# A two-layer cross-attention block on eight cores: new order and new engines for the set-up of its first stage

## Chip, cores and metric

The kernel runs on all 8 cores of one Trainium2 chip. The metric is the device time in microseconds of the slowest core. The batch of 32 sequences is cut over the cores, 4 sequences of 64 tokens each, and the cores don't talk to each other. The median of three runs before the change is 218.72 us (217.56 to 219.32).

## What is computed

Two blocks run one after the other on `x` (32 x 64 x 256) with a context of the same shape. The first is a decoder layer with 16 heads of 16 columns, the second has 16 heads of 128 columns and appends one bias key and one bias value to each head. All is fp32.

```python
# block 0 (heads of 16 columns)
ln_out = layernorm(hidden_states, ln1_s, ln1_b)
q, k, v = jnp.split(ln_out @ w_qkv + b_qkv, 3, axis=-1)
ctx = merge_heads(attention(q, k, v, ltor_mask))     # scores * mask - 10000 * (1 - mask), softmax
x = hidden_states + ctx @ w_ao + b_ao
ln_out = layernorm(x, ln2_s, ln2_b)
q = ln_out @ w_q + b_q
k, v = jnp.split(encoder_states @ w_kv + b_kv, 2, axis=-1)
x = x + merge_heads(attention(q, k, v, cross_mask)) @ w_co + b_co
x = x + gelu(layernorm(x, ln3_s, ln3_b) @ w1 + b1) @ w2 + b2
# block 1 (heads of 128 columns), twice, with wk1/wv1 and wk2/wv2 on the context
h = _layer_norm(x, ln1_scale, ln1_offset)
kh, vh = heads of kv_in @ wk + bk and kv_in @ wv + bv, each with bias_k / bias_v appended
x = res + softmax(qh @ kh / sqrt(128)) @ vh @ wo + bo
# then layer norm and a gelu MLP of 1024 columns
```

## The kernel before

Everything of one core stays on chip: `x` as two tiles of 128 tokens, the context transposed in `c`, K and V of the wide block in `kT` and `v`. Each fp32 product of a weight is made of three products of fp32r halves: `three_halves` (L254) multiplies high by high, high by low and low by high. So each weight unit (128 x 1024, the first two 128 x 512) goes through the same steps. SP loads it into one of 5 `stage` buffers (L431), ACT copies it to `ring_hi` (L539), and then DVE (L670, units in `LO_BY_DVE`) or GpSimd (L494) subtracts to get `ring_lo`. A `stage` buffer is free once its low half is done. 9 ring slots hold the units for PE.

One list, `STEPS`, sets the order of all engines. It is built by `layer_steps` and by tables that place further steps before a given one: `SPLITS_BEFORE` (the splits of units, in order of use), `FILLS_BEFORE` (K and V products of the wide block, which depend only on the context, and serve as filling), `SINGLES_BEFORE` and `WARM_BEFORE` (products without a use, which keep PE busy). Each engine walks the list in order and executes its share of each step; semaphores tie them together, and an engine never skips ahead. The steps of the first stage are: `stats` and `z` of norm 0 (DVE L641 to L677, power on GpSimd L504), `turn` (PE transposes z, ACT writes `hT_hi` L552, DVE `fill` L688 and `hT_lo` L693), `K0` and `Q0` for two parts (PE products, DVE writes `k0` L703, ACT writes `q0` L560), then per quad `S0` (scores, masks on DVE L729 and L731), `E0` (peak and shift on DVE, exponential on ACT), `T0` (PE transposes, ACT `probsT` L579), `O0` and `ctx0`, and at last `out0` and `add` (DVE L809, the residual and the start of norm 1). PE's fills rotate over three banks, and a fill waits until the engine that reads the bank's former content is done.

Set-up of constants stands in the same list: `set_up` (bias masks of q, DVE L661), `mask` (`masked`, L658) and `bias_keys` (`bk_rel`, L665) on DVE, the difference of the value biases on GpSimd (L507). That difference is stored to `bv_scratch` in DRAM and loaded back as rows in all partitions (`bv_rel`, L439), 256 KB for each two head pairs. `rows` holds bias rows used by V0, by the residual and at the norms' ends. SP issues all DMAs from one queue, in the order of its program, and a wait of SP stops all loads behind it.

Of the kernel before, what the change touches and what calls it, by code (L numbers as in the profile page):

```python
# [26 lines left out]
P = 128  # L27
# [3 lines left out]
T = B * SEQ  # L31
# [31 lines left out]
BV_SLOTS = 4  # L63

# [16 lines left out]
ROW_PARTS = ((0, 2), (2, 4), (4, 8))  # L81
# [37 lines left out]
def placed(steps, items, before):  # L119
# [34 lines left out]
    ("turn", 0): 2, ("K0", SELF, 0): 1, ("E0", SELF, 0): 2, ("E0", SELF, 1): 1, ("T0", SELF, 1): 1, ("O0", SELF, 1): 1, ("T0", SELF, 3): 1,  # L154
# [6 lines left out]
LO_BY_DVE = {("self", "k"), ("self", "q"), ("kv", 8), ("w2", 0, 0), ("kv", 9), ("kv", 11), ("qo", 12)}  # L161

SINGLES_BEFORE = {
    ("split_c",): ("Q0", SELF, 0), ("K0", CROSS, 0): ("ctx0", SELF, 1), ("K0", CROSS, 1): ("ctx0", SELF, 1), ("V0", SELF): ("T0", SELF, 0),
# [4 lines left out]
    ("turn", 0): 10, ("K0", SELF, 0): 3, ("turn", 5): 23, ("up", 1, 0): 9,  # L169
# [89 lines left out]
def build(nc, dram, out):  # L259
    with ExitStack() as ctx:  # L260
# [16 lines left out]
        power = sb("power", [P, NT])  # L277
        stage = [sb(f"stage_{n}", [P, UNIT]) for n in range(STAGES)]
# [4 lines left out]
        stats, mv, rstd = sb("stats", [P, NT, 6]), sb("mv", [P, NT, 2]), sb("rstd", [P, NT])  # L283
# [37 lines left out]
        c_loaded, masks_loaded, y_stored = sem("c_loaded"), sem("masks_loaded"), sem("y_stored")  # L321
        rows_loaded = [sem(f"rows_{n}_loaded") for n in range(len(ROW_PARTS))]
        bv_loaded, bv_ready, bv_stored = sem("bv_loaded"), sem("bv_ready"), sem("bv_stored")
        bv_rel_loaded = [sem(f"bv_rel_{n}_loaded") for n in range(BV_SLOTS)]
        unit_loaded = [sem(f"unit_{n}_loaded") for n in range(STAGES)]
        constants = {("V0", SELF): "v0 ones", ("mask",): "masked", ("bias_keys",): "bk", ("set_up",): "bias masks"}
        set_up = signal("set_up", ["power"] + [constants[st] for st in STEPS if st in constants])
# [7 lines left out]
        eps_done, rstd_done = signal("eps_done", each(named("stats"), NT)), signal("rstd_done", each(named("stats"), NT))  # L335
# [89 lines left out]
        def _(sp):  # L425
# [7 lines left out]
            def load_bias_rows(chunk):  # L433

                if chunk >= BV_SLOTS:

                    sp.wait_ge(dve_took.sem, dve_took.after(("V", (chunk - BV_SLOTS + 1) * BV_CHUNK - 1)))
                n = BV_CHUNK * 2 * HD1
                sp.dma_start(bv_rel[chunk % BV_SLOTS][:, :], dram["bv_scratch"][chunk * n:(chunk + 1) * n].partition_broadcast(P))\  # L439
                    .then_inc(bv_rel_loaded[chunk % BV_SLOTS], DMA)  # L440

# [45 lines left out]
        def _(pool):  # L487
            def step(st):
# [9 lines left out]
                elif kind == "stats":  # L498
# [3 lines left out]
                    for t in range(NT):  # L502
                        pool.wait_ge(eps_done.sem, eps_done.after(st + (t,)))
                        pool.tensor_tensor(rstd[:, t:t + 1], rstd[:, t:t + 1], power[:, t:t + 1], ALU.pow).then_inc(rstd_done.sem, 1)  # L504
                    if key[0] == 0:
                        pool.wait_ge(bv_loaded, DMA)
                        pool.tensor_tensor(bv_raw[:, 0, :], bv_raw[:, 0, :], bv_raw[:, 1, :], ALU.subtract).then_inc(bv_ready, 1)  # L507
                elif st == ("ctx0", SELF, 0):

                    pool.wait_ge(rows_loaded[0], DMA)  # L510
# [17 lines left out]
        def _(act):  # L528
            def step(st):
# [53 lines left out]
                elif kind in ("K", "Q"):  # L583
# [3 lines left out]
                    if st == named("K")[0]:  # L587
                        act.wait_ge(set_up.sem, set_up.after("bk"))
# [40 lines left out]
        def _(dve):  # L629
# [4 lines left out]
            def moments(n, add):  # L634
# [12 lines left out]
                def add_eps(t):  # L647
                    dve.wait_ge(mv_done.sem, mv_done.after(st + (t,)))
                    dve.tensor_scalar(rstd[:, t:t + 1], mv[:, t, 1:2], EPS, None, ALU.add).then_inc(eps_done.sem, 1)

                for move, t in ((add, 0), (spread, 0), (add, 1), (gather, 0), (add_eps, 0), (spread, 1), (gather, 1), (add_eps, 1)):
                    move(t)

            def step(st):
                kind, key = st[0], st[1:]
                if kind == "mask":
                    dve.wait_ge(masks_loaded, DMA)
# [480 lines left out]
```

## Time and profile before

| | |
|---|---|
| median of 3 runs | 218.72 us (217.56 to 219.32) |
| the profiled execution | 218.39 us |
| its slowest core's span (core 5) | 216.4 us |
| PE, DVE, ACT, POOL busy | 196.7, 143.2, 135.3, 104.3 us |
| HBM read | 27.09 MB, 127 GB/s over the span |

The span runs from the first to the last instruction of a core. All times in rows are from the start of the span. In the column of TensorE's granted clock, 1.00 is also shown for the stretch before the first recorded change of a core, so the spacing of products says more there.

### The profile page before, as it was taken

To read this page: it belongs to the slowest core of one execution; us is meant where nothing else is said; L and a number is where in the kernel's file an instruction comes from. 1 tells how busy PE (TensorE), PEld (TensorE's weight loads), DVE (VectorE), ACT (ScalarE), POOL (GpSimd) and SP (SyncE) were. 2 spreads that over 40 slices of the span, in tenths; PEclk is the share of its full clock that TensorE was granted. 3 is DMA by queue.
4 is the path that set the end of the run, shared out by engine and by line. 5 is a ranking of instruction groups with operands and counts; after the bars stand their busy time and mean duration, and the time that the engine had idled before them with its cause. 6 is when DMAs were issued, how large, how long until landed. Compare 5 with 4: busy or idle time off the path is not lost.

```text
span 216.4 us, 4324 instructions; the slowest of 8 cores (212.5 to 216.4 us)
## 1 busy us (share of the span) xinstructions
PE 196.7 (91%) x1677; PEld 184.1 (85%) x1677; DVE 143.2 (66%) x327; ACT 135.3 (63%) x271; POOL 104.3 (48%) x62
## 2 busy tenths in 40 slices
PE   1597979899979989999999999999999999988994
PEld 1586969888969879998899999997989999877993
DVE  2568974876988778997566556529377656546781
ACT  2356787045676648945778787696547977750830
POOL 2356669921340764599017462478920458316400
PEclk9999996999999999999999999999999999999999
DMA  4993999990202652667403335314673050000001
GB/s 91 227 269 63 244 351 227 215 364 14 97 22 78 183 216 61 222 197 263 126 3 142 105 114 180 92 33 170 196 192 100 3 185 14 0 0 3 2 0 48
DMA packets 9444, 27.65 MB, mean 128 GB/s; under 512 B 1040, under 2 KB 2256, under 8 KB 9424
## 3 DMA queue, kind: packets, MB, share of 16 engines
q1 hardware_dynamic: 9424, 27.38, 42.4%
q8 instruction: 13, 0.21, 0.4%
q14 instruction: 7, 0.06, 0.1%
HBM read 27.09 MB, written 0.28 MB: 127 GB/s over the span
## 4 chain that ended last, share of the span: by engine, by line
PE 64%; DVE 11%; POOL 8%; ACT 8%; DMA 3%; issue 3%; SPq 1%; DVEq 0%; ACTq 0%
PE fill L254 32%; PE acc L254 13%; PE C L1005 7%; POOL ring_lo L494 6%; PE S L984 4%; DMA stage<-in_w_units 3%; PE S L912 3%; ACT ring_hi L539 2%; PE PT L922 2%; PE PT L994 2%; DVE z L677 1%; POOL rstd L504 1%; PE C L934 1%; DVE stats L641 1%; DVE acc L809 1%
## 5 line engine op out<-in xcount | busy, mean ns | idle before, releaser
L494 POOL TENSOR_TENSOR ring_lo<-stage,ring_hi 128x1024 fp32r<-128x1024 f32 x38 | 92.1, 2436 | 88.7 <-ACT ring_hi L539 88.7
L539 ACT ACTIVATE ring_hi<-stage 128x1024 fp32r<-128x1024 f32 (+1 forms) x45 | 45.9, 1042 | 7.4 <-DMA stage<-in_w_units 7.3
L254 PE MATMUL fill<-hT_hi,ring_hi 128*128 128x256 f32 x108 | 33.3, 311 | 3.3 <-ACT hT_hi L552 2.7
L254 PE MATMUL fill<-hT_hi,ring_lo 128*128 128x256 f32 x108 | 31.2, 292 | 0.0
L254 PE MATMUL fill<-hT_lo,ring_hi 128*128 128x256 f32 x108 | 29.8, 294 | 0.0
L790 DVE SCALAR_TENSOR_TENSOR ctxT_lo<-C,small_sb,ctxT_hi 128x256 fp32r<-128x256 f32 x32 | 14.0, 480 | 19.0 <-ACT ctxT_hi L613 19.0
L254 PEld LDWEIGHTS fill<-hT_hi,ring_hi 128*128 128x128 f32 x108 | 21.5, 199 | 5.4 <-issue 2.6
L592 ACT ACTIVATE kT_early<-fill,bk_rel 128x256 f32<-128x256 f32 x28 | 11.8, 472 | 19.7 <-PE fill L254 19.7
L254 PEld LDWEIGHTS fill<-hT_hi,ring_lo 128*128 128x128 f32 x108 | 21.7, 201 | 0.0
L254 PE MATMUL fill<-ring_hi,c_hi 128*128 128x256 f32 x68 | 21.1, 310 | 0.5 <-DVE k L703 0.5
L254 PE MATMUL fill<-c_hi,ring_hi 128*128 128x256 f32 x68 | 20.1, 296 | 1.2 <-issue 0.9
L254 PEld LDWEIGHTS fill<-hT_lo,ring_hi 128*128 128x128 f32 x108 | 20.9, 201 | 0.2
L254 PE MATMUL acc<-ring_hi,ctxT_hi 128*128 128x256 f32 x72 | 19.8, 297 | 0.0
L254 PE MATMUL fill<-ring_lo,c_hi 128*128 128x256 f32 x68 | 19.7, 290 | 0.0
L254 PE MATMUL fill<-ring_hi,c_lo 128*128 128x256 f32 x68 | 19.7, 290 | 0.0
L254 PE MATMUL fill<-c_lo,ring_hi 128*128 128x256 f32 x68 | 19.2, 283 | 0.0
L254 PE MATMUL fill<-c_hi,ring_lo 128*128 128x256 f32 x68 | 19.2, 282 | 0.0
L254 PE MATMUL acc<-ring_lo,ctxT_hi 128*128 128x256 f32 x72 | 18.5, 280 | 0.0
L1005 PE MATMUL C<-blocks,v 128*128 128x128 f32 x128 | 17.1, 277 | 1.2 <-ACT blocks L607 1.1
L1005 PEld LDWEIGHTS C<-blocks,v 128*128 128x128 f32 x128 | 15.6, 191 | 1.8 <-ACT blocks L607 1.8
L594 ACT ACTIVATE q<-fill,small_sb 128x256 f32<-128x256 f32 x32 | 13.4, 470 | 5.1 <-PE fill L254 5.1
L607 ACT ACTIVATE blocks<-PT 64x256 f32<-64x256 f32 x32 | 12.0, 376 | 5.7 <-PE PT L994 5.5
(106 smaller groups left out, 478.8 us busy)
## 6 DMA issues: line engine op xcount, KB each, us to landing
stage<-in_w_units SPq DMA_DIRECT2D x43, 512.0 KB, 4.0
bv_rel<-bv_scratch SPq DMA_DIRECT2D x8, 256.0 KB, 7.2
stage<-in_w_units SPq DMA_DIRECT2D x2, 256.0 KB, 6.8
rows_sb<-in_rows SPq DMA_DIRECT2D x2, 256.0 KB, 10.1
rows_sb<-in_rows SPq DMA_DIRECT2D x1, 512.0 KB, 11.9
x_sb<-in_x SPq DMA_DIRECT2D x1, 256.0 KB, 3.5
heads<-in_cT SPq DMA_DIRECT2D x1, 256.0 KB, 7.9
out<-x_sb SPq DMA_DIRECT2D x2, 128.0 KB, 1.8
```

Of the source, the lines that this page charges most:

```text
L254: done = pe.matmul(out, weights(a, part), moving(b, part), start=(first and n == 0), stop=(last and n == len(products) - 1))
L494: pool.tensor_tensor(lo[:, 0:n_w], raw(key[0])[:, 0:n_w], hi[:, 0:n_w].bitcast(F32), ALU.subtract).then_inc(unit_lo[False].sem, 1)
L539: act.activation(unit(u)[0][:, 0:n_w], raw(u)[:, 0:n_w], ACT.Copy).then_inc(unit_hi.sem, 1)
L592: last = act.activation(dst[:, odd, :, 0:SEQ], by_seq(src), ACT.Identity, bias=bk_rel[:, 2 * g + odd:2 * g + odd + 1])
L594: last = act.activation(dst[:, odd, :], src, ACT.Identity, bias=col("bq1", 2 * g + odd))
L607: last = act.activation(blocks[g % 2][part, :, :, part].rearrange("p e t q -> p t e q"), pt[part, :, :, :], ACT.Copy)
L790: dve.scalar_tensor_tensor(ctxT[g % CTX_SLOTS][1][:, odd, :], C[:, odd * T:(odd + 1) * T], col("xv1", 2 * g + odd), ctxT[g % CTX_SLOTS][0] ...
L912: last = pe.matmul(by_seq(s_bank(st)[:, b * T:(b + 1) * T]), q0[:, part, own, :, :].rearrange("p e q -> p (e q)"), k0[:, part, :, own * SE ...
L922: last = pe.transpose(PT[:, i * P:(i + 1) * P], scores[j][:, i * P:(i + 1) * P], const("ident"))
L984: last = pe.matmul(s_bank(st)[odd * SEQ:(odd + 1) * SEQ, b * KEYS:(b + 1) * KEYS], q[g % Q_SLOTS][:, odd, tok], kT[g % KV_SLOTS][:, odd, b ...
L994: last = pe.transpose(PT[:, first:first + P], probs[g % 2][:, t * P:(t + 1) * P], const("ident"))
L1005: last = pe.matmul(C[:, first:first + P], v[g % KV_SLOTS][:, t, odd * HD1:(odd + 1) * HD1], blocks[g % 2][:, odd, t, :], start=True, stop= ...
```

## The change

- The bias differences are stored in 16 copies, and each 8 partitions read their own copy.
- The masks are loaded in two parts (self, cross), the rows in parts of 1, 3 and 4 instead of 2, 2 and 4, `x` and the context with one contiguous run per partition. The order of SP's loads is new.
- GpSimd makes `masked` (in two parts) and `bk_rel`, and the low half of the unit of Q, which DVE made before.
- In the norms the addition of eps is gone. A third group in `stats` with count 0 and a sum of squares of D x EPS makes `bn_aggr` give variance plus eps.
- PE's products without a use multiply a tile of ones, filled by DVE's first instruction, where they transposed `ident` after its load. They are plain fp32 products, so two passes each. There are 13 + 6 + 2 in the first stage instead of 10 + 3 turns of one pass, and 12 + 5 at the end instead of 23 + 9.
- In `STEPS`, `set_up` moves before the first turn. The split of the unit `("self","vo")` moves from before the first `K0` to before the first `S0`, the split of the context from before the first `Q0` to behind that.

```diff
-ROW_PARTS = ((0, 2), (2, 4), (4, 8))
+ROW_PARTS = ((0, 1), (1, 4), (4, 8))
...
-    s = norm_steps(0) + [("set_up",)] + [(kind, SELF, p) for p in range(KD) for kind in ("K0", "Q0")] + [("mask",), ("bias_keys",)]
+    s = norm_steps(0)[:2] + [("set_up",)] + norm_steps(0)[2:] + [("mask", SELF)] + [(kind, SELF, p) for p in range(KD) for kind in ("K0", "Q0")]
     s += narrow_steps(SELF)
-    s += norm_steps(1) + [("Q0", CROSS, p) for p in range(KD)]
+    s += [("mask", CROSS)] + norm_steps(1) + [("Q0", CROSS, p) for p in range(KD)]
...
-    ("turn", 0): 2, ("K0", SELF, 0): 1, ("E0", SELF, 0): 2, ("E0", SELF, 1): 1, ("T0", SELF, 1): 1, ("O0", SELF, 1): 1, ("T0", SELF, 3): 1,
+    ("turn", 0): 2, ("S0", SELF, 0): 1, ("E0", SELF, 0): 2, ("E0", SELF, 1): 1, ("T0", SELF, 1): 1, ("O0", SELF, 1): 1, ("T0", SELF, 3): 1,
...
-LO_BY_DVE = {("self", "k"), ("self", "q"), ("kv", 8), ("w2", 0, 0), ("kv", 9), ("kv", 11), ("qo", 12)}
+LO_BY_DVE = {("self", "k"), ("kv", 8), ("w2", 0, 0), ("kv", 9), ("kv", 11), ("qo", 12)}
...
-    ("split_c",): ("Q0", SELF, 0), ("K0", CROSS, 0): ("ctx0", SELF, 1), ("K0", CROSS, 1): ("ctx0", SELF, 1), ("V0", SELF): ("T0", SELF, 0),
+    ("split_c",): ("E0", SELF, 0), ("bias_keys",): ("S0", SELF, 1), ("K0", CROSS, 0): ("ctx0", SELF, 1), ("K0", CROSS, 1): ("ctx0", SELF, 1), ("V0", SELF): ("T0", SELF, 0),
...
-    ("turn", 0): 10, ("K0", SELF, 0): 3, ("turn", 5): 23, ("up", 1, 0): 9,
+    ("turn", 0): 13, ("K0", SELF, 0): 6, ("S0", SELF, 0): 2, ("turn", 5): 12, ("up", 1, 0): 5,
...
                     if st == named("K")[0]:
-                        act.wait_ge(set_up.sem, set_up.after("bk"))
+                        act.wait_ge(set_up_by_pool.sem, set_up_by_pool.after(("bias_keys",)))
...
-                def add_eps(t):
-                    dve.wait_ge(mv_done.sem, mv_done.after(st + (t,)))
-                    dve.tensor_scalar(rstd[:, t:t + 1], mv[:, t, 1:2], EPS, None, ALU.add).then_inc(eps_done.sem, 1)
-
-                for move, t in ((add, 0), (spread, 0), (add, 1), (gather, 0), (add_eps, 0), (spread, 1), (gather, 1), (add_eps, 1)):
+                for move, t in ((add, 0), (spread, 0), (add, 1), (gather, 0), (spread, 1), (gather, 1)):
...
+            dve.memset(warm[:, :], 1.0).then_inc(set_up.sem, 1)
             dve.memset(power[:, :], -0.5).then_inc(set_up.sem, 1)
+            dve.memset(stats[:, :, 6:8], 0.0)
+            dve.memset(stats[:, :, 8], D * EPS).then_inc(set_up.sem, 1)
...
-                        pe.transpose(PT[:, 0:P], const("ident"), const("ident"))
+                        pe.matmul(PT[:, 0:P], warm[:, :], warm[:, :], start=True, stop=True)
...
-    dram["bv_scratch"] = nc.dram_tensor("bv_scratch", (LAYERS * NH * HD1,), F32, kind="Internal").ap()
+    dram["bv_scratch"] = nc.dram_tensor("bv_scratch", (COPIES, LAYERS * NH * HD1), F32, kind="Internal").ap()
```

SP's new order of issue: x, small, unit 0, bias values, unit 1, self mask, unit 2, context, unit 3, then (after GpSimd's difference) the store of 16 copies, rows part 0, late small, units 4 and 5, then (after the store has landed) the first bias rows, unit 6, rows part 1, unit 7, bias rows 1, unit 8, cross masks, unit 9. Before, the store stood behind rows and small, unit 5 behind the wait for the store, and the masks between units 2 and 3.

GpSimd's own order, from its first power (norm 0) to the addition of the bias row to x (`x_sb<-x_sb,rows_sb`). Before:

```order
L504 TENSOR_TENSOR rstd<-rstd,power 128x1 x2
L507 TENSOR_TENSOR bv_raw<-bv_raw 32x128
L494 TENSOR_TENSOR ring_lo<-stage,ring_hi 128x1024
L497 TENSOR_TENSOR c_lo<-heads,c_hi 128x512
L494 TENSOR_TENSOR ring_lo<-stage,ring_hi 128x1024 x5
L512 TENSOR_TENSOR x_sb<-x_sb,rows_sb 128x512
```

The same stretch of GpSimd's order after the change:

```order
L515 TENSOR_TENSOR rstd<-mv,power 128x1 x2
L518 TENSOR_TENSOR bv_raw<-bv_raw 32x128
L505 TENSOR_TENSOR ring_lo<-stage,ring_hi 128x512
L523 TENSOR_SCALAR masked<-masks 128x64
L505 TENSOR_TENSOR ring_lo<-stage,ring_hi 128x1024
L508 TENSOR_TENSOR c_lo<-heads,c_hi 128x512
L505 TENSOR_TENSOR ring_lo<-stage,ring_hi 128x1024 x2
L526 TENSOR_TENSOR bk_rel<-small_sb 128x32
L505 TENSOR_TENSOR ring_lo<-stage,ring_hi 128x1024 x3
L531 TENSOR_TENSOR x_sb<-x_sb,rows_sb 128x512
```

Q's low half (128x512) and the self mask come in ahead of the unit `("self","vo")`, and `bk_rel` stands behind the low halves of the first two K/V units.

ACT's order from the splits of the two first units to the first K (`kT_early`) and the first turned scores. Before:

```order
L539 ACTIVATE ring_hi<-stage 128x512 x2
L552 ACTIVATE hT_hi<-fill,small_sb 128x256 x2
L539 ACTIVATE ring_hi<-stage 128x1024
L542 ACTIVATE c_hi<-heads 128x512
L560 ACTIVATE q<-fill,bq_par,small_sb 128x4x64 x4
L539 ACTIVATE ring_hi<-stage 128x1024 x2
L569 ACTIVATE scores<-S 128x2x4x64
L592 ACTIVATE kT_early<-fill,bk_rel 128x4x64 x2
L579 ACTIVATE probsT<-PT 128x512
```

The same stretch of ACT's order after the change:

```order
L558 ACTIVATE ring_hi<-stage 128x512 x2
L571 ACTIVATE hT_hi<-fill,small_sb 128x256 x2
L579 ACTIVATE q<-fill,bq_par,small_sb 128x4x64 x4
L558 ACTIVATE ring_hi<-stage 128x1024
L561 ACTIVATE c_hi<-heads 128x512
L558 ACTIVATE ring_hi<-stage 128x1024 x2
L588 ACTIVATE scores<-S 128x2x4x64
L611 ACTIVATE kT_early<-fill,bk_rel 128x4x64 x2
L598 ACTIVATE probsT<-PT 128x512
```

The splits of the unit `("self","vo")` and of the context have moved behind all four activations of Q.

## Rows read from the trace of the kernel before

**Rows 1.** Spans of three cores (us) and their mean granted clock

```profile
core 2: 212.5 us, clock 0.992
...
core 5: 216.4 us, clock 0.992
...
core 7: 214.7 us, clock 0.992
```

**Rows 2.** Timeline of DVE, first residual addition, on core 2 and core 7

```profile
39.88 0.43 DVE L809 TENSOR_TENSOR acc<-acc,x_sb 128x256 f32<-128x256 f32 x1 [0.72 <-PE acc L254]
...
42.01 0.43 DVE L809 TENSOR_TENSOR acc<-acc,x_sb 128x256 f32<-128x256 f32 x1 [0.72 <-PE acc L254]
```

**Rows 3.** Chain of waits, core 5: start, us, what

```profile
11.89 5.07 PE fill L254 x22
...
21.50 1.66 PE fill L254 x12
...
23.60 0.86 PE S L912 x4
24.47 1.43 PE fill L254 x12
...
34.80 2.56 PE fill L254 x12
...
43.73 0.44 DVE acc L809
```

**Rows 4.** Timeline of ACT, core 5: start, us, instruction [idle before <-releaser]

```profile
9.36 0.63 ACT L539 ACTIVATE ring_hi<-stage 128x512 fp32r<-128x512 f32 x1 [0.54 <-DMA stage<-in_w_units]
...
11.27 0.56 ACT L552 ACTIVATE hT_hi<-fill,small_sb 128x256 fp32r<-128x256 f32 x1 [0.83 <-DVE fill L688]
...
16.98 1.02 ACT L560 ACTIVATE q<-fill,bq_par,small_sb 128x256 f32<-128x256 f32 x2 [1.48 <-PE fill L254]
...
23.20 0.84 ACT L592 ACTIVATE kT_early<-fill,bk_rel 128x256 f32<-128x256 f32 x2 [1.78 <-PE fill L254]
...
27.22 0.60 ACT L579 ACTIVATE probsT<-PT 128x512 f32<-128x512 f32 x1 [0.22 <-PE PT L922]
28.65 0.84 ACT L592 ACTIVATE kT_early<-fill,bk_rel 128x256 f32<-128x256 f32 x2 [0.83 <-PE fill L254]
...
33.17 0.60 ACT L569 ACTIVATE scores<-S 128x512 f32<-128x512 f32 x1 [0.60 <-DVE S L740]
```

**Rows 5.** Timeline of GpSimd (POOL), core 5

```profile
13.55 2.38 POOL L494 TENSOR_TENSOR ring_lo<-stage,ring_hi 128x1024 fp32r<-128x1024 f32 x1 [2.53 <-ACT ring_hi L539]
15.88 1.28 POOL L497 TENSOR_TENSOR c_lo<-heads,c_hi 128x512 fp32r<-128x512 f32 x1
19.03 4.73 POOL L494 TENSOR_TENSOR ring_lo<-stage,ring_hi 128x1024 fp32r<-128x1024 f32 x2 [1.86 <-ACT ring_hi L539]
```

**Rows 6.** Timeline of PE's weight loads, core 5, the turns without a use

```profile
4.50 2.00 PEld L872 LDWEIGHTS PT<-small_sb 128*128 128x128 f32 x10 [4.50 <-DMA small_sb<-in_small]
```

**Rows 7.** Timeline of ACT, core 2, second pair of Q

```profile
13.21 1.02 ACT L560 ACTIVATE q<-fill,bq_par,small_sb 128x256 f32<-128x256 f32 x2 [0.56 <-PE fill L254]
```

**Rows 8.** Stretches of core 7: busy us (xcount) of PE, PEld, DVE, ACT, POOL; clock; DMA

```profile
8.50:11.80 3.30, 0.47 (x2) 0.30 (x2) 1.94 (x4) 1.15 (x3) 0.45 (x1) 1.00 1.02 325
11.90:15.20 3.30, 2.85 (x13) 2.85 (x14) 2.30 (x5) 2.23 (x4) 1.07 (x1) 0.50 1.01 192
```

**Rows 9.** Timeline of ACT, core 7, high half of Q's weights

```profile
9.82 0.63 ACT L539 ACTIVATE ring_hi<-stage 128x512 fp32r<-128x512 f32 x1 [1.42 <-DMA stage<-in_w_units]
```

**Rows 10.** Timeline of DVE, core 5: `bk_rel`, and norm 4

```profile
17.27 0.18 DVE L665 TENSOR_TENSOR bk_rel<-small_sb 128x32 f32<-128x32 f32 x1
...
147.32 0.15 DVE L649 TENSOR_SCALAR rstd<-mv 128x1 f32<-128x1 f32 x1
...
147.85 0.18 DVE L645 BATCH_NORM_AGGREGATE mv<-stats 128x2 f32<-128x6 f32 x1
148.07 0.15 DVE L649 TENSOR_SCALAR rstd<-mv 128x1 f32<-128x1 f32 x1
```

More of the change, by code:

```diff
@@ L63 @@
 BV_SLOTS = 4
+COPIES = 16
 SMALL, n_small = {}, 0
@@ L320, in build @@
         x_loaded, small_loaded, late_small_loaded = sem("x_loaded"), sem("small_loaded"), sem("late_small_loaded")
-        c_loaded, masks_loaded, y_stored = sem("c_loaded"), sem("masks_loaded"), sem("y_stored")
+        c_loaded, y_stored = sem("c_loaded"), sem("y_stored")
+        masks_loaded = [sem(f"masks_{n}_loaded") for n in range(2)]
         rows_loaded = [sem(f"rows_{n}_loaded") for n in range(len(ROW_PARTS))]
-        bv_loaded, bv_ready, bv_stored = sem("bv_loaded"), sem("bv_ready"), sem("bv_stored")
+        bv_loaded, bv_stored = sem("bv_loaded"), sem("bv_stored")
         bv_rel_loaded = [sem(f"bv_rel_{n}_loaded") for n in range(BV_SLOTS)]
         unit_loaded = [sem(f"unit_{n}_loaded") for n in range(STAGES)]
-        constants = {("V0", SELF): "v0 ones", ("mask",): "masked", ("bias_keys",): "bk", ("set_up",): "bias masks"}
-        set_up = signal("set_up", ["power"] + [constants[st] for st in STEPS if st in constants])
+        constants = {("V0", SELF): "v0 ones", ("set_up",): "bias masks"}
+        set_up = signal("set_up", ["warm", "power", "eps"] + [constants[st] for st in STEPS if st in constants])
+        set_up_by_pool = signal("set_up_by_pool", ["bv"] + named("mask", "bias_keys"))
         zeros = signal("zeros", ["v0", "early keys", "late keys", "blocks"])
@@ L438, in load_bias_rows, with load_masks @@
                 n = BV_CHUNK * 2 * HD1
-                sp.dma_start(bv_rel[chunk % BV_SLOTS][:, :], dram["bv_scratch"][chunk * n:(chunk + 1) * n].partition_broadcast(P))\
+                sp.dma_start(bv_rel[chunk % BV_SLOTS][:, :],
+                             dram["bv_scratch"][:, chunk * n:(chunk + 1) * n].unsqueeze(1).to_broadcast([COPIES, P // COPIES, n]))\
                     .then_inc(bv_rel_loaded[chunk % BV_SLOTS], DMA)
+            def load_masks(w):
+                first, end = ((0, SEQ), (SEQ, (1 + B) * SEQ))[w - 1]
+                sp.dma_start(masks[:, first:end], dram["masks"][:, first:end]).then_inc(masks_loaded[w - 1], DMA)
             def load_rows(part):
@@ L502, in step @@
                     for t in range(NT):
-                        pool.wait_ge(eps_done.sem, eps_done.after(st + (t,)))
-                        pool.tensor_tensor(rstd[:, t:t + 1], rstd[:, t:t + 1], power[:, t:t + 1], ALU.pow).then_inc(rstd_done.sem, 1)
+                        pool.wait_ge(mv_done.sem, mv_done.after(st + (t,)))
+                        pool.tensor_tensor(rstd[:, t:t + 1], mv[:, t, 1:2], power[:, t:t + 1], ALU.pow).then_inc(rstd_done.sem, 1)
                     if key[0] == 0:
                         pool.wait_ge(bv_loaded, DMA)
-                        pool.tensor_tensor(bv_raw[:, 0, :], bv_raw[:, 0, :], bv_raw[:, 1, :], ALU.subtract).then_inc(bv_ready, 1)
+                        pool.tensor_tensor(bv_raw[:, 0, :], bv_raw[:, 0, :], bv_raw[:, 1, :], ALU.subtract).then_inc(set_up_by_pool.sem, 1)
+                elif kind == "mask":
+                    w = key[0]
+                    first, end = ((0, SEQ), (SEQ, (1 + B) * SEQ))[w - 1]
+                    pool.wait_ge(masks_loaded[w - 1], DMA)
+                    pool.tensor_scalar(masked[:, first:end], masks[:, first:end], 1.0, MASKED, ALU.subtract, ALU.mult).then_inc(set_up_by_pool.sem, 1)
+                elif kind == "bias_keys":
+                    pool.wait_ge(late_small_loaded, DMA)
+                    pool.tensor_tensor(bk_rel[:, :], col("bk1", 0, LAYERS * NH), col("xk1", 0, LAYERS * NH), ALU.subtract).then_inc(set_up_by_pool.sem, 1)
                 elif st == ("ctx0", SELF, 0):
-                    pool.wait_ge(rows_loaded[0], DMA)
+                    pool.wait_ge(rows_loaded[1], DMA)
                     pool.wait_ge(z_done.sem, z_done.after(("z", 0, NT - 1)))
@@ L640, in spread @@
                         dve.wait_ge(x_added.sem, x_added.after(("add", n - 1, t)))
-                    dve.bn_stats(stats[:, t, :], residual(n, t)).then_inc(stats_done.sem, 1)
+                    dve.bn_stats(stats[:, t, 0:6], residual(n, t)).then_inc(stats_done.sem, 1)
                 def gather(t):
@@ L672, in step @@
                     dve.wait_ge(x_loaded, DMA)
+                    dve.wait_ge(set_up.sem, set_up.after("eps"))
                     moments(0, lambda t: None)
```

44 lines of the change are left out of this document (22 added, 22 removed).

## The prediction

> **What bounds the kernel now.** I read the spans of the cores first [rows 1]: 212.5 to 216.4 us, so the slowest core, 5, sets the time, and most of the difference must arise in one place. Next the first addition to the residual (`acc`, the end of self-attention) on three cores: 39.88 us on core 2, 42.01 on core 7 [rows 2], 43.73 on core 5 [rows 3]. Span minus that time is 172.6, 172.7 and 172.7 us. So whatever happens before that addition reaches the end one for one, and everything behind it is a fixed length in this profile. The change edits almost only the part before it, and I work out when that addition comes on core 5.
>
> Then the chain of waits of core 5 [rows 3]. Two things are to be seen. PE's products come at two levels: 12 products of 256 columns take 1.43 us at 24.47 but 2.56 at 34.80, and the 22 from 11.89 take 5.07, the lower level again (1.2 instead of 2.4 GHz). And the chain hops over ACT, PE and DVE in strict program order, so a late step anywhere holds what is queued behind it. ACT's timeline [rows 4] shows its waits: for the weights of Q (until 9.36), 0.83 for DVE at 11.27, and, after the first K (23.20), only 0.22, 0.83 and 0.60 us until 33.17. GpSimd's timeline [rows 5] shows a loose queue: it waits 1.86 us before 19.03.
>
> **First stage (gain).** The ones: 13 products of full fp32 are 26 passes; ten passes took 2.00 us at the lower level [rows 6], so 26 take about 5.2 us and PE is busy from 1.1 to 6.3 us, then come the turn of z and 12 more passes. The clock should therefore be up when the first projection starts. The low half of Q leaves DVE, so the 0.83 us in which ACT waited for DVE's `fill` goes [rows 4]: the second hT_hi ends at 11.0 instead of 11.8, its low halves at 11.85. The 24 products of K and Q go at 1.43/12 = 0.119 us; the fourth fill waits for its bank until DVE has taken the first K (about 13.5), so it ends at 14.3 and ACT's second pair of Q starts at 14.4 instead of 16.98 [rows 4]: 2.6 us earlier. Lower bound of the gain: if the clock falls again before the projections, 0.6 us. Core 2, which had the high level here, started that pair at 13.21 [rows 7], so the reading is a consistent one. GpSimd's share (the bias difference, then Q's low half, about 1.28 us, the 512-column row of rows 5) ends near 11.4, before PE wants it at 12.2: hidden by PE's wait for hT_lo.
>
> **GpSimd's queue (loss).** Before, the unit `("self","vo")` was split on ACT ahead of Q, so GpSimd made its low half and c's at 13.55 to 17.16, beside PE's projections [rows 5]. Now ACT reaches that unit only after the last Q activation (15.4): high half until 16.5. Behind it in GpSimd's order stand its low half 2.38, c_lo 1.28, two K/V units 4.73 [rows 5], and then the new `bk_rel`, estimated at 0.2 (bounds: DVE's 32 columns took 0.18 us [rows 10], GpSimd's 512 columns 1.28 [rows 5]). Sum 8.6: `bk_rel` is there at 25.1. Before, it was DVE's and ready long ahead. ACT's first K now waits for it, at 25.1 instead of 23.20 [rows 4]: 1.9 us later despite the 2.6 gained. PE too: V needs the unit's low half (18.9, before 18.8), and the first K product, which began at 21.50 in the chain [rows 3], needs the first K/V unit's low half, now 16.5 + 2.38 + 1.28 + 2.37 = 22.5. Behind ACT's wait stand the copy of the turned scores, the next split and the exponentials, for which PE and DVE wait.
>
> **The clock in the new gap (loss).** Between the second S (ends about 15.9) and 22.5 PE has only V's 12 products. Core 7 shows what such idling does: with PE busy 0.47 us of 3.3 it then ran at a granted 0.50, 13 products in 2.85 us [rows 8]. The Trainium skill, "TensorE: Matmul & The Clock Gate", the section on the HAM clock gate, says that the array's default is half rate and that idling brings it back; by that rule the ones at the start cannot keep the clock for the stage after them, and the trace agrees (0.50 on core 7). So the first K product, a turn and the third S start at 1.2 GHz: 2.56 and 1.72 instead of 1.43 and 0.86 for the K product and the S [rows 3], and about 0.4 more for the turn, some 2.4 us in all. Part of that hides: the three ACT waits [rows 4] can take up 0.8 of 1.65 us by my count of the order (PE's K fill after the turn still has to finish). I take 1.2 us net; bounds -0.8 (clock stays up, waits absorb) and +2.6 (it comes up one step later). The scores' exponential of 33.17 comes 1.9 + 1.2 = 3.1 later, and so the addition.
>
> **Norms (gain).** `add_eps` goes: the second addition of eps starts 0.22 behind its bn_aggr, and the first holds the second bn_stats by another 0.2 [rows 10]: 0.4 in a norm whose chain runs over DVE, which are norms 1, 4 and 5; in 2 and 3 GpSimd comes late with the power, in 0 the weights decide. Sum -1.2 (bounds -0.6 to -1.6; three extra elements in bn_aggr cost nothing visible).
>
> **The rest.** Masks in two parts: the self part is made by GpSimd while it waits for ACT, the cross part before the power of norm 1, where GpSimd idled for DVE; both hidden, at most 0.7 us late for the power of norm 1. DVE's freed 0.6 us stand beside PE's work: 0. The 16 copies of the bias rows: no V step waited for them in this trace (they appear in no wait), so 0; 0.24 MB more is written, behind 3 MB of loads, and unit 4 is wanted later than before: 0, at most 0.5. Rows in other parts are wanted after 22 and 34 us: 0. x in 128 packets instead of 256: up to 0.3 us sooner, but ACT waits for Q's weights, not for x: 0; the bias load that now precedes them costs as little. The later ones (12 and 5 products for 23 and 9 turns) are as many passes: 0.
>
> **Sum.** The profiled execution: span 216.4, time 218.39, so 2.0 around it. 218.39 + 1.9 + 1.2 - 1.2 = 220.3. That execution is 0.33 under the median of the three runs (218.72), so 220.6, or 0.9% slower. About 1% is what a measurement of this kernel can tell from no change: 216.5 to 220.9.
>
> **Rivals.**
> - *The later waits swallow the queue.* PE's clock stays up and ACT's three waits take their full 1.65 us: 218.72 + 1.9 - 1.65 - 1.2 = 217.8, no change. For it: nobody needs K itself for long. Against it: each wait in rows 4 ends on PE or DVE work that itself follows ACT.
> - *GpSimd's queue never decides; faster.* If the new order keeps `bk_rel` ready by 20.6 (23.20 less the 2.6 gained), the whole gain passes: 218.72 - 2.6 - 1.2 = 214.9. It needs the queue 4.5 us shorter than its rows add up to, or ACT splitting the unit before Q; the tipping point is 20.6. For it: core 2 had this stage fast and ended at 212.5.
> - *Clock lost in the first stage too; much slower.* On a core whose Q weights come late (9.82 on core 7 [rows 9]) PE idles between the ones and the projections; then the gain is 0.6 instead of 2.6: 220.6 + 2.0 = 222.6.
> - *The copies do not help.* Even then the time stays as forecast, since nothing waited for them; it changes no number.
>
> **How the numbers follow.** Forecast 64%, its own range 219.4 to 222.2, a little over half of it below 220.9; swallowed 18% (217.8); faster 9% (214.9); clock lost 9% (222.6). Faster by over 1%: 0.09; within 1%: 0.18 + 0.35 = 0.53; slower: 0.29 + 0.09 = 0.38. The range that leaves out two in ten runs from the swallowed case to a little past the clock's: 217.7 to 222.8.
>
> **What would show it.** Right: ACT's first K released by GpSimd's `bk_rel` near 25 us on a core whose Q weights land at 9.3 (some 16 us after them on any core); GpSimd busy without a gap from the unit's low half to `bk_rel`; PE's V and K products with gaps before them and K's at half rate; the end 172.7 - 1.2 us behind the addition. Wrong: first K at or before 21 us, GpSimd waiting for ACT in between, or a DMA ending these waits.

## The result and the profile after

The changed kernel takes 221.27 us, the median of 4 runs (from 221.24), against 218.55 us of 4 runs of the kernel before beside them. The ratio is 1.014, with a 95% interval of 1.008 to 1.020: slower. One of the four runs, 235.88 us, fell on a lowered clock of a whole die, and all ratios and means here leave such executions out.

The spans and clocks of four cores of the profiled execution (221.24 us), which answer to [rows 1]:

```profile
core 2: 215.4 us, clock 0.990
core 3: 219.0 us, clock 0.982
...
core 5: 218.1 us, clock 0.974
core 6: 214.0 us, clock 1.000
```

Core 3 is the slowest now. Its first addition to the residual and norm 4, in the timeline of DVE (start, us, instruction, idle before and who ended it):

```profile
47.08 0.43 DVE L821 TENSOR_TENSOR acc<-acc,x_sb 128x256 f32<-128x256 f32 x1 [0.72 <-PE acc L255]
...
149.05 0.43 DVE L821 TENSOR_TENSOR acc<-acc,x_sb 128x256 f32<-128x256 f32 x1 [0.66 <-PE acc L255]
...
150.78 0.20 DVE L664 BATCH_NORM_AGGREGATE mv<-stats 128x2 f32<-128x9 f32 x1
151.04 1.15 DVE L687 TENSOR_SCALAR z<-acc,mv,rstd 128x256 f32<-128x256 f32 x2
```

The addition starts at 47.08, where core 5 had it at 43.73 before [rows 3], and 171.9 us follow it. On the other cores 171.8 to 172.3 us follow. So the stage before the addition lost time, and what lies behind it gained a little.

ACT's timeline of core 3 shows where, beside [rows 4]:

```profile
9.97 0.63 ACT L558 ACTIVATE ring_hi<-stage 128x512 fp32r<-128x512 f32 x1 [1.92 <-DMA stage<-in_w_units]
...
16.60 1.02 ACT L579 ACTIVATE q<-fill,bq_par,small_sb 128x256 f32<-128x256 f32 x2 [1.48 <-PE fill L255]
17.51 1.05 ACT L558 ACTIVATE ring_hi<-stage 128x1024 fp32r<-128x1024 f32 x1
...
27.20 0.84 ACT L611 ACTIVATE kT_early<-fill,bk_rel 128x256 f32<-128x256 f32 x2 [5.66 <-POOL bk_rel L526]
...
32.13 0.84 ACT L611 ACTIVATE kT_early<-fill,bk_rel 128x256 f32<-128x256 f32 x2 [0.74 <-PE fill L255]
...
36.66 0.60 ACT L588 ACTIVATE scores<-S 128x512 f32<-128x512 f32 x1 [0.61 <-DVE S L752]
```

ACT stands idle for 5.66 us in front of the first K, and GpSimd's `bk_rel` ends that wait. The unit `("self","vo")` is copied at 17.51, behind the last Q. GpSimd's timeline of the same core, beside [rows 5]:

```profile
18.64 2.35 POOL L505 TENSOR_TENSOR ring_lo<-stage,ring_hi 128x1024 fp32r<-128x1024 f32 x1 [6.18 <-ACT ring_hi L558]
20.96 1.28 POOL L508 TENSOR_TENSOR c_lo<-heads,c_hi 128x512 fp32r<-128x512 f32 x1
22.20 4.69 POOL L505 TENSOR_TENSOR ring_lo<-stage,ring_hi 128x1024 fp32r<-128x1024 f32 x2
26.86 0.24 POOL L526 TENSOR_TENSOR bk_rel<-small_sb 128x32 f32<-128x32 f32 x1
...
46.34 1.07 POOL L523 TENSOR_SCALAR masked<-masks 128x256 f32<-128x256 f32 x1
48.48 1.15 POOL L515 TENSOR_TENSOR rstd<-mv,power 128x1 f32<-128x1 f32 x2 [1.07 <-DVE mv L664]
...
150.46 1.15 POOL L515 TENSOR_TENSOR rstd<-mv,power 128x1 f32<-128x1 f32 x2 [0.53 <-DVE mv L664]
```

It idles 6.18 us for ACT's copy and then works without a gap until `bk_rel` is done. The chain of waits of core 3 runs through exactly these instructions:

```profile
12.22 4.35 PE fill L255 x20
...
16.60 1.02 ACT q L579 x2
17.62 0.95 ACT ring_hi L558
...
18.64 2.35 POOL ring_lo L505
21.00 1.24 POOL c_lo L508
22.24 4.66 POOL ring_lo L505 x2
26.89 0.22 POOL bk_rel L526
```

The clock of the first stage, in stretches of core 3 (us of the stretch, its length, then busy us and count of PE, PEld, DVE, ACT and POOL, the granted clock, the DMA share and GB/s):

```profile
9.70:13.10 3.40, 1.74 (x9) 1.32 (x10) 1.43 (x4) 1.54 (x3) 1.71 (x2) 1.00 0.99 314
13.10:16.50 3.40, 3.40 (x18) 3.40 (x17) 2.35 (x2) 1.02 (x2) 0.00 (x0) 0.50 0.99 278
16.50:20.00 3.50, 2.30 (x13) 1.63 (x11) 2.02 (x4) 3.40 (x6) 1.36 (x1) 1.00 1.00 228
20.00:23.40 3.40, 1.67 (x12) 1.49 (x12) 2.60 (x7) 1.54 (x3) 3.40 (x3) 1.00 0.81 258
```

The projections ran at 1.2 GHz (0.50): Q's weights had come late, and PE had been busy for 1.74 us of the stretch before. The gap ahead of K, from 16.5 on, kept 2.4 GHz. On core 5 it was the other way round, and core 1 fell too, but was back at 1.00 before K. The first three lines are core 5's, the last is core 1's:

```profile
15.50:18.90 3.40, 1.06 (x8) 0.73 (x7) 3.26 (x6) 2.70 (x5) 3.20 (x2) 1.00 0.79 167
18.90:22.30 3.40, 2.19 (x12) 1.93 (x11) 1.94 (x6) 0.43 (x1) 3.40 (x3) 0.50 1.02 242
22.30:25.70 3.40, 3.40 (x17) 3.31 (x17) 1.33 (x2) 1.03 (x3) 1.86 (x2) 0.50 0.96 285
...
16.87:20.28 3.41, 2.71 (x12) 2.44 (x13) 1.47 (x5) 0.93 (x1) 3.32 (x2) 0.50 0.85 202
```

### The profile page after: what moved, and what is told of

It reads as the page before. It is cut to its first block, busy times and chain, and to the rows that moved or that the text cites. A ratio compares the mean times of both kernels' runs of the same rounds, so it can differ in the third digit from the quotient of the medians.

```text
span 219.0 us, 4382 instructions; the slowest of 8 cores (213.8 to 219.0 us)
## 1 busy us (share of the span) xinstructions
PE 200.8 (92%) x1708; PEld 188.1 (86%) x1708; DVE 141.3 (65%) x315; ACT 135.1 (62%) x271; POOL 107.2 (49%) x66
## 4 chain that ended last, share of the span: by engine, by line
PE 69%; ACT 9%; POOL 8%; DVE 7%; DMA 3%; issue 2%; SPq 1%; DVEq 0%; ACTq 0%
PE fill L255 35%; PE acc L255 16%; PE C L1020 7%; POOL ring_lo L505 6%; PE S L999 4%; DMA stage<-in_w_units 3%; ACT ring_hi L558 3%; ACT scores L594 2%; PE PT L937 2%; PE PT L1009 2%; ACT kT_early L611 1%; PE C L949 1%; POOL rstd L515 1%; PE S L927 1%; DVE z L687 1%
## 5 line engine op out<-in xcount | busy, mean ns | idle before, releaser
L505 POOL TENSOR_TENSOR ring_lo<-stage,ring_hi 128x1024 fp32r<-128x1024 f32 (+1 forms) x39 | 93.3, 2408 | 92.3 <-ACT ring_hi L558 92.3
L255 PE MATMUL fill<-hT_hi,ring_hi 128*128 128x256 f32 x108 | 32.6, 306 | 3.0 <-ACT hT_hi L571 2.7
L255 PE MATMUL fill<-hT_hi,ring_lo 128*128 128x256 f32 x108 | 30.7, 288 | 0.0
L255 PEld LDWEIGHTS fill<-hT_hi,ring_hi 128*128 128x128 f32 x108 | 21.0, 195 | 4.5 <-issue 2.9
L255 PEld LDWEIGHTS fill<-hT_hi,ring_lo 128*128 128x128 f32 x108 | 21.2, 196 | 0.0
L613 ACT ACTIVATE q<-fill,small_sb 128x256 f32<-128x256 f32 x32 | 13.4, 470 | 5.1 <-PE fill L255 5.0
```

The lines of the kernel that those rows point to most:

```text
L255: done = pe.matmul(out, weights(a, part), moving(b, part), start=(first and n == 0), stop=(last and n == len(products) - 1))
L505: pool.tensor_tensor(lo[:, 0:n_w], raw(key[0])[:, 0:n_w], hi[:, 0:n_w].bitcast(F32), ALU.subtract).then_inc(unit_lo[False].sem, 1)
L613: last = act.activation(dst[:, odd, :], src, ACT.Identity, bias=col("bq1", 2 * g + odd))
```

## The experiments

Each kernel was compared with the kernel before on the same chip. The ratios, and means over the eight cores of each profiled execution (us), read from the timelines: when ACT starts on Q's weights, how long from there to the second pair of Q, to the first K and to the first addition, and the rest behind it. A row of means comes from one execution, and Q's weights, which the same order of loads brought at 7.83 us in one and 8.37 in another (before, e4), differ from one to the next.

| kernel | ratio (95%) | Q weights | to second Q | to K | to addition | rest |
|---|---|---|---|---|---|---|
| before | 1 | 7.83 | 7.05 | 13.32 | 34.16 | 172.68 |
| changed | 1.014 (1.008 to 1.020) | 7.84 | 5.69 | 16.44 | 36.30 | 172.07 |
| e1 old places of two splits | 0.9954 (0.9923 to 0.9985) | 8.91 | 6.25 | 13.43 | 32.75 | 172.14 |
| e2 `bk_rel` by DVE | 1.0102 (1.0071 to 1.0133) | 7.77 | 5.67 | 16.06 | 36.54 | 171.96 |
| e3 both | 0.9937 (0.9909 to 0.9965) | 8.17 | 6.04 | 12.35 | 32.52 | 172.16 |
| e4 before, eps in `bn_aggr` | 0.9973 (0.9952 to 0.9994) | 8.37 | 7.10 | 13.55 | 33.90 | 171.85 |
| e5 before, ones | 1.0010 (0.9982 to 1.0038) | 8.74 | 6.21 | 12.54 | 32.48 | 172.69 |
| e6 e3, more ones | 0.9930 (0.9903 to 0.9957) | 8.40 | 5.58 | 11.84 | 31.73 | 172.06 |
| e7 e3, one copy | 0.9928 (0.9899 to 0.9958) | 8.22 | 5.66 | 11.93 | 32.61 | 171.88 |
| e8 e3, Q's low half by DVE | 0.9978 (0.9945 to 1.0012) | 8.14 | 6.79 | 13.21 | 33.27 | 172.08 |
| e9 e3, bias load behind Q's | 0.9941 (0.9908 to 0.9975) | 8.61 | 5.88 | 12.11 | 32.91 | 172.10 |
| e10 e9, more ones | 0.9922 (0.9897 to 0.9947) | 8.60 | 5.74 | 11.99 | 32.31 | 172.10 |

**e1: the two splits at their old places.**

```diff
-    ("turn", 0): 2, ("S0", SELF, 0): 1,
+    ("turn", 0): 2, ("K0", SELF, 0): 1,
...
-    ("split_c",): ("E0", SELF, 0),
+    ("split_c",): ("Q0", SELF, 0),
```

Expected: 

> The changed kernel with one thing undone: the splits of the unit (self, vo) and of the context stand again ahead of the Q activations. Theory (GpSimd's queue behind the last Q activation costs the time): GpSimd does the unit's and the context's low halves beside PE's projections again, so bk_rel is ready some 13 us after Q's weights instead of 16 to 17, the first K follows it, and the kernel is 2 to 3 us faster than the changed one: ratio to the kernel before 1.000 (0.996 to 1.004). Rival (the new order of loads with 16 copies and late Q weights costs it): still 1.010 to 1.016.

Measured: 217.16 us. These two words in two tables turn 1.4% slower into 0.5% faster: about 4.1 us, where 2 to 3 had been expected. No run moves one of the two splits without the other. GpSimd's timeline on the slowest core, 5, whose Q weights came only at 10.66:

```profile
13.45 2.37 POOL L505 TENSOR_TENSOR ring_lo<-stage,ring_hi 128x1024 fp32r<-128x1024 f32 x1 [0.29 <-ACT ring_hi L558]
15.78 1.28 POOL L508 TENSOR_TENSOR c_lo<-heads,c_hi 128x512 fp32r<-128x512 f32 x1
19.75 4.73 POOL L505 TENSOR_TENSOR ring_lo<-stage,ring_hi 128x1024 fp32r<-128x1024 f32 x2 [2.69 <-ACT ring_hi L558]
24.44 0.25 POOL L526 TENSOR_TENSOR bk_rel<-small_sb 128x32 f32<-128x32 f32 x1
```

The unit's and the context's low halves lie beside the projections again, and the queue has 2.69 us of air before 19.75. The first K comes 13.4 us after Q's weights in the mean, 3.0 less than in the changed kernel, and the first addition 3.6 less. K still waits for `bk_rel`, 2.05 us on this core.

**e2: `bk_rel` by DVE again, the splits as changed.**

```diff
-                elif kind == "bias_keys":
-                    pool.wait_ge(late_small_loaded, DMA)
-                    pool.tensor_tensor(bk_rel[:, :], ...
+                elif kind == "bias_keys":
+                    dve.wait_ge(late_small_loaded, DMA)
+                    dve.tensor_tensor(bk_rel[:, :], ...
```

Expected: 

> The changed kernel with bk_rel made by DVE at the same step, nothing else. Theory: the first K is then released by PE's fill, which waits for the low half of the first K/V unit, some 1 us sooner than bk_rel: ratio 1.008 to 1.010. Rival (the wait for bk_rel itself is the whole loss, PE's products are no second limit): 1.000 to 1.003. Rival (ACT's later waits swallow that wait): 1.014 as the changed kernel.

Measured: 220.7 us. ACT's row of the first K on the slowest core, 1:

```profile
25.29 0.84 ACT L608 ACTIVATE kT_early<-fill,bk_rel 128x256 f32<-128x256 f32 x2 [4.67 <-PE fill L255]
```

The wait is still 4.67 us, and now PE's product ends it, which itself needs the low half of the first K/V unit from the same queue. K came 0.4 us sooner in the mean, not the 1 us that was expected, and the first addition no sooner (36.54 us behind the weights against 36.30). The ratio is 0.4% below the changed kernel's and the intervals overlap, so who makes `bk_rel` is at most a small part of the loss. The order of GpSimd's low halves is the rest.

**e3: both undone.** The edits of e1 and e2 together.

Expected: 

> The changed kernel with both undone, the splits ahead of Q and bk_rel by DVE. Theory: the first K starts before that of the kernel before, since the ones and the shorter norms are left as gains: ratio 0.992 to 0.998. Rival (loads): above 1.005.

Measured: 216.9 us, 0.6% faster than the kernel before: the rest of the change is a gain. Between e2 and e3 the splits alone are worth 1.65% (3.6 us).

**e4: the kernel before, with eps in `bn_aggr` and nothing else.**

```diff
-                        pool.tensor_tensor(rstd[:, t:t + 1], rstd[:, t:t + 1], power...
+                        pool.tensor_tensor(rstd[:, t:t + 1], mv[:, t, 1:2], power...
...
-                for move, t in ((add, 0), (spread, 0), (add, 1), (gather, 0), (add_eps, 0), (spread, 1), (gather, 1), (add_eps, 1)):
+                for move, t in ((add, 0), (spread, 0), (add, 1), (gather, 0), (spread, 1), (gather, 1)):
```

Expected: 

> The kernel before with the addition of eps taken into bn_aggr, nothing else. By the forecast (0.4 us in each of three norms) 217.3 us, ratio 0.9945; by the spans of the changed kernel (span less the first residual addition is 172.0 instead of 172.7) 0.6 us, ratio 0.997, since the two powers on GpSimd then stand back to back and the second waits for the first.

Measured: 217.73 us. The rest behind the first addition is 171.83 to 171.89 us on all eight cores, 0.8 less than the 172.6 to 172.8 before. So the norms bring 0.6 to 0.8 us.

**e5: the kernel before, with the ones.**

```diff
-    ("turn", 0): 10, ("K0", SELF, 0): 3, ("turn", 5): 23, ("up", 1, 0): 9,
+    ("turn", 0): 13, ("K0", SELF, 0): 6, ("turn", 5): 12, ("up", 1, 0): 5,
...
-                        pe.transpose(PT[:, 0:P], const("ident"), const("ident"))
+                        pe.matmul(PT[:, 0:P], warm[:, :], warm[:, :], start=True, stop=True)
```

Expected: 

> The kernel before with one part of the change: products of ones from a tile that VectorE sets in the first microsecond, 13 ahead of the first transposes and 6 ahead of the first K products, and 12 and 5 in place of 23 and 9 later on. Theory (what the cores of the changed kernel showed): the second pair of Q activations comes about 5.4 us after Q's weights where these are early (by about 8.5 us) and 6.6 us after them where they are late, as there the clock falls before the projections; the slowest core is a late one, so the ratio is 0.996 to 1.000. Rival A, my forecast's own term: every core gains 2.6 us there and it passes to the end, ratio 0.988 (0.985 to 0.991). Rival B: what is gained early is lost again in the gap ahead of K, on all cores, ratio 0.999 to 1.004, with the open stretch at half clock moved behind 17 us.

Measured: 218.23 us, no change. Rival A, the forecast's 2.6 us on every core, is out. In the profiled execution seven cores keep the clock through the projections and core 2 does not; core 2 is the slowest, at 215.4 us. The first K comes 0.8 us sooner after Q's weights in the mean, and nothing of that is lost behind it. But that execution is not a typical one. At 217.40 us it was the shortest of the twelve, and five of its cores had a mean granted clock of 1.000, where each of the other eleven had three such cores at most. Over all twelve the spans of the eight cores have a mean of 214.6 us, against 214.8 for the kernel before beside them. So it is not that the mean core gained and one late core hid it: the mean core gained next to nothing either. The ratio lies in rival B's band. The trace shows no fall in the gap ahead of K, and what takes the gain away in the other executions stays open.

**e6: e3 with five more products of ones.**

```diff
-    ("turn", 0): 13, ("K0", SELF, 0): 6, ("S0", SELF, 0): 2,
+    ("turn", 0): 13, ("K0", SELF, 0): 11, ("S0", SELF, 0): 2,
```

Expected: 

> The version with both parts undone (0.9937 of the kernel before) with 11 instead of 6 products of ones ahead of the first K products. Theory: on cores whose Q weights are late the clock now stays at its upper level through the projections, which is worth about 1.2 us there, and the slowest core is mostly such a one; ratio 0.988 to 0.992. Rival: the five more products, about 1.3 us of TensorE, stand in front of the first projections and delay them on cores with early weights, or the clock falls all the same in front of them; ratio 0.994 to 1.000.

Measured: 216.73 us. The ratio falls between the two expectations and can't be told from e3. Through the projections the clock now held on seven cores and fell on core 7, the slowest:

```profile
8.80:12.20 3.40, 1.79 (x11) 1.18 (x10) 1.30 (x3) 2.25 (x4) 1.71 (x2) 1.00 0.99 332
12.20:15.60 3.40, 3.40 (x18) 3.40 (x18) 1.92 (x2) 1.89 (x4) 2.97 (x2) 0.50 1.04 294
```

**e7: e3 with one copy of the bias rows.** `COPIES = 16` becomes `COPIES = 1`.

Expected: 

> The version with both parts undone (0.9937 of the kernel before), but with one copy of the bias scratch in place of sixteen. Theory: nobody who sets the end waits for these rows, so the copies are worth nothing: ratio 0.991 to 0.997, with the rows' landing some 1 us later (7.2 in place of 6.3 us). Rival: the broadcasts from one row hold other loads back (Q or K weights of the first units, or the rows that the first residual addition needs), and the ratio goes above 0.997.

Measured: 216.66 us, no different from e3. For the landing one core does not do: on the slowest cores it is 9.1 us (median of eight loads) with one copy and 9.5 in e3 with sixteen. Over the eight cores these medians are 9.0 to 11.1 us with one copy (mean 9.5) and 8.2 to 9.5 with sixteen (mean 8.6), about the 1 us that was expected. The 6.3 us against 7.2 that the expectation started from are one core each too: over all cores the rows landed in 7.0 us in the changed kernel and in 6.5 before.

**e8: e3 with Q's low half by DVE.**

```diff
-LO_BY_DVE = {("self", "k"), ("kv", 8), ...
+LO_BY_DVE = {("self", "k"), ("self", "q"), ("kv", 8), ...
```

Expected: 

> The version with both parts undone (0.9937 of the kernel before), but with the low half of Q's weights again by VectorE (0.69 us) and not by GpSimd (1.27 us). Theory: with the splits of (self, vo) and the context ahead of K again, GpSimd is free at Q's weights, so its slower subtraction delays the low products by up to 0.6 us on each core, less what VectorE's own turn copies lose when it does it: ratio 0.991 to 0.995. Rival: VectorE is the late engine there (its turn copies stand behind the subtraction), and the ratio is 0.996 to 1.000, so that giving Q's low half to GpSimd was worth 0.5 to 1.3 us.

Measured: 217.93 us, which is the rival's band: with GpSimd doing it the kernel is about 0.9 us faster (0.9937 against 0.9978, though the intervals overlap). Over all executions the spans of the eight cores have a mean of 213.6 us here, 213.1 in e3 and 212.5 in e7, which also leaves Q's low half on GpSimd. ACT's timeline on core 2 has the old wait back:

```profile
10.69 0.56 ACT L568 ACTIVATE hT_hi<-fill,small_sb 128x256 fp32r<-128x256 f32 x1 [0.83 <-DVE fill L698]
```

On 512 columns GpSimd takes 1.27 us and DVE 0.69. The Trainium skill, "GPSIMD Engine Reference", the section on engine selection, recommends VectorE for elementwise work since GpSimd is about half as fast on two inputs; the rows agree on the speed (1.8 times), and the move most likely paid all the same, since DVE was the late engine there and GpSimd had nothing to do.

**e9 and e10: e3 with the bias load behind Q's weights, without and with the five more ones.** Why this pair: the time seemed to follow the core with the latest Q weights.

```diff
-            sp.dma_start(bv_raw[:, :, :], dram["bv_xv"]).then_inc(bv_loaded, DMA)
             load_unit(1)
+            sp.dma_start(bv_raw[:, :, :], dram["bv_xv"]).then_inc(bv_loaded, DMA)
```

Expected of e9: 

> The version with both parts undone (0.9937 of the kernel before), but with the raw bias rows (32 KB) loaded behind Q's weights as before the change, not ahead of them. Theory: the time follows the core on which Q's weights land last (9.1 to 10.7 us in the traces so far, with the slowest core among the late ones in each), and these 32 KB are a small part of what is in flight; ratio 0.990 to 0.996. Rival: they stand in front of Q's weights on the slowest core and cost it 0.5 us or more, so ratio 0.991 or less and the latest Q weights of the eight cores before 9.0 us.

Expected of e10: 

> The kernel of the run before with 11 instead of 6 products of ones ahead of the first K products. Theory: the ones bring 1.2 us to most cores but not to the one with the latest Q weights, where the clock falls all the same, so nothing on top: ratio within 0.003 of the run before. Rival: with Q's weights earlier on every core the clock holds on all eight, and the ratio is 0.988 or less.

Measured: 217.01 and 216.75 us. Neither differs from e3, and the latest Q weights still come at 9.48 and 9.92 us. But these traces, and e3's, show why early cores don't win either. In e10, core 3 has its Q weights at 7.80 and the clock up through the projections, and ends at 214.5 us, as late as core 1 with 9.92 (214.6). Its chain of waits:

```profile
8.91 3.87 DMA bv_scratch<-bv_raw
...
12.81 0.63 SPq L443
...
13.48 0.56 SPq L435
...
14.08 0.62 SPq L453
...
14.74 14.01 DMA stage<-in_w_units
...
28.78 1.06 ACT ring_hi L555
```

The stretches around it, in the columns of above:

```profile
26.57:29.99 3.42, 1.05 (x6) 0.62 (x6) 2.68 (x6) 2.00 (x6) 0.08 (x1) 1.00 0.98 313
29.99:33.40 3.41, 3.03 (x14) 3.03 (x15) 1.21 (x4) 2.20 (x5) 3.41 (x2) 0.50 1.09 257
33.40:36.82 3.42, 3.42 (x19) 3.42 (x17) 0.69 (x1) 2.33 (x3) 3.42 (x3) 0.50 0.98 220
```

A weight unit issued at 14.7 us, behind SP's wait for the stored bias rows, lands after 14 us. ACT stands in program order behind it for 1.42 us, PE idles with it, and then PE's clock is at 0.50 for 6.8 us. In e3 core 6 has the same: 12.41 us for the load issued at 16.10, then 0.50 from 28.9 to 35.8. These two cores need 23.2 and 22.5 us from K to the first addition, where the cores of the two traces that stay at 1.00 behind K need 19.0 to 19.4.

So the latest Q weights are not what picks the slowest core: it was the core that had them in five of the twelve traces. In eleven of the twelve the slowest core had 6.8 us or more at 0.50 ahead of its first addition. In the twelfth, the kernel before, it had 3.4 us, and projections at the lower level before any change of its clock was recorded.

## Why the prediction was right, and where it was not

The forecast was 220.6 us, within 217.7 to 222.8; measured 221.27. The sum holds partly because two errors cancel. Its terms, on the slowest core of each trace (core 5 before [rows 3, 4], core 3 after):

| stretch | before | after | predicted | measured |
|---|---|---|---|---|
| until Q's weights | 9.36 | 9.97 | 0 | +0.61 |
| to the second pair of Q | 7.62 | 6.63 | -2.6 | -0.99 |
| to the first K | 6.22 | 10.60 | +4.5 | +4.38 |
| to the exponential of the third S | 9.97 | 9.46 | +1.2 | -0.51 |
| to the first addition | 10.56 | 10.42 | 0 | -0.14 |
| to the end | 172.65 | 171.91 | -1.2 | -0.74 |
| sum | 216.38 | 218.99 | +1.9 | +2.61 |

- **Everything before the first addition passes to the end.** It held: span minus addition is 172.6 to 172.8 us before and 171.8 to 172.3 after on all cores.
- **GpSimd's queue.** It held in place and size. The prediction had 10.7 us from the second Q to `bk_rel`'s release, and 10.60 came. K waited for `bk_rel` on core 3, with GpSimd busy without a gap. On the slowest core K came 17.2 us after Q's weights, not 15.7, because the stage before it ran at the lower clock; on core 6 it came 16.0 after them. On two of the cores, 5 and 7, PE's product ended the wait, as the same queue had delayed that too and it ran at the lower level. e1 shows the cause by taking it away, and e2 shows that `bk_rel` itself is little of it.
- **First stage. This term was too large.** From the weights to the second Q six cores needed 5.4 us, 2.2 less than the 7.62 of [rows 4] and not 2.6, and the two with the latest weights, 3 and 4, needed 6.6, as the clock fell before the projections. I had that case as a rival (0.09) with 0.6 us of gain; it gave 0.99. The mistake was to give the slowest core the clock that most cores have. The mean over the cores went from 7.05 to 5.69, so core 5, from which I took the whole term, also had more to gain than others. Q's low half is worth about 0.5 us of it: the quickest cores need 5.9 us in e8 and 5.4 in e3. The rest of the 0.75 between these two means goes with the clock, which fell before the projections on six cores in e8's trace and on three in e3's. What the ones brought is not shown: 0.84 us in the trace of e5, next to nothing over its twelve executions.
- **The clock in the gap. This step failed.** I predicted a fall to 1.2 GHz between the second S and the K products, by core 7's stretch in [rows 8]. The slowest core did not have it. Of the eight, cores 1, 5 and 7 fell, and on core 1 the clock was up again before K; in e2's trace, with the same gap, four fell (1, 2, 3 and 5). Core 0 of the changed kernel kept 1.00 through its whole gap:

```profile
12.50:15.90 3.40, 1.88 (x9) 1.17 (x7) 2.28 (x5) 3.10 (x5) 1.68 (x1) 1.00 0.97 281
15.90:19.30 3.40, 1.66 (x12) 1.49 (x12) 2.60 (x6) 1.55 (x2) 3.40 (x3) 1.00 1.03 191
19.30:22.70 3.40, 2.46 (x19) 2.44 (x20) 2.16 (x4) 0.00 (x0) 3.40 (x3) 1.00 0.96 342
```

  As I read it, V's 12 products inside the gap made the difference to [rows 8], a stretch with two short instructions. On the three cores that fell, the fall came within 0.8 us of the first of them, with PE busy for 1.06 to 1.08 us of the stretch ahead; on the other five a stretch that holds all twelve (1.66 us) kept 1.00. No run took them out. Where the clock was up for K the exponential came 9.5 us after it instead of 10.0, inside my lower bound (-0.8). On cores 5 and 7 it was 10.6, so even there the fall cost 0.6 net and not 1.2. The Trainium skill, "TensorE: Matmul & The Clock Gate", the section on HAM oscillation, shows a kernel whose waits for DMA bring the half rate back at each tile. Here core 5 agrees with it (0.50 behind the stretch with 1.06 us of work), and so do cores 1 and 7, while on the five other cores the clock stayed up over the same gap.
- **The two errors.** The clock was lost in the first stage (+1.6 against the term) and kept in the gap (-1.7). They are nearly of one size, which nothing in the working foresaw: that the total came so close is luck.
- **From the exponential to the first addition.** I took this for a fixed length, and on the slowest core it was (10.56 and 10.42 us), but because both have one more fall there: 0.50 from 34.0 to 37.4 us on core 5 before, from 37.0 to 40.4 on core 3 after. Cores 1 and 6 of the changed kernel have none there and need 9.0 us. From K to the addition the cores of the changed kernel need 18.5 to 21.2 us, and the order among them is that of such falls.
- **Norms.** Right in mechanism, too large by 0.4 us: -1.2 was predicted, -0.74 came, and -0.8 in e4. I counted both additions of eps as time gained. In norm 4 DVE's second `bn_aggr` comes 1.73 us after the first addition (149.05 to 150.78), where it came 1.87 after it, and the second `z` starts some 0.86 behind that, where it was 1.04 (147.85 [rows 10] to 148.89). That is 0.14 and 0.18 us in place of my 0.2 and 0.2, so 0.3 in a norm. Three such norms would give 0.96; the 0.2 that is left I have not traced.
- **The rest.** Costed at nothing, and shown as nothing in the time: the copies (e7), the order of the bias load (e9) and the later products without a use (172.69 us behind the addition in e5, 172.68 before). Q's weights came 0.61 us later on the slowest core, but no later in the mean (7.83 and 7.84). The power of norm 1 was not late for the cross mask: GpSimd still idled 1.07 us between the two.
- **The rivals.** "The later waits swallow the queue" fell: its 217.8 would need K's delay to be gone at the exponential, and that came 3.5 us later than before. "GpSimd's queue never decides; faster" fell on the release of K. Its other condition, ACT splitting the unit ahead of Q, is e1 and e3, and they took 217.2 and 216.9 us, not the 214.9 that I gave it, as the first stage and the norms gained less than its 2.6 and 1.2. "Clock lost in the first stage too" had its condition come true on the slowest core. Its 222.6 counted the loss in the gap as well, which was not there.

## What to carry to other kernels

When a split or cast moves behind another step, count its engine's queue, not only the step: two low halves on GpSimd that had lain beside PE's work, and two more behind them, stood in line for 8.6 us with `bk_rel` once the first began later, and ACT and PE waited at the end of the line. On eight cores a term that depends on when a load lands or on the clock should be worked out for the slowest core, not for the common one. And one profiled execution is one draw: what it shows of the clock should be held against the spans of all executions before it is put down to an edit, as e5 shows. A bundle of edits can hide a good part: here the same change without its two moved splits is 0.5% faster than the kernel before, where with them it is 1.4% slower.

## What the hardware showed that I had not expected

- In e6 core 7 fell to 0.50 behind a stretch in which PE was busy for 1.79 us, and the changed kernel's core 0 kept 1.00 behind one with 1.66. These rows don't say what decides between them, and it stays open.
- `bn_aggr` over three groups of statistics took 0.20 us, where it took 0.18 with two [rows 10], so taking eps in costs almost nothing there.
- Sixteen copies of a row in DRAM sped up its spreading over 128 partitions only a little: means over the eight cores of 8.6, 9.0 and 9.1 us with sixteen (e3, e9, e10), 9.5 with one (e7). That is one execution each, and the time did not change.
- GpSimd's smallest operations are short: 0.24 us for 32 columns of a subtraction, against 2.35 for 1024, so a small one costs little by itself and much by its place in the queue.
